# A selective scan on one core: softplus as one ScalarE operation a block, other orders on TensorE and ScalarE, loops written out

### What is the reference?

```python
xz = einsum('btc,ec->bte', xr, W_in);  xc, z = split(xz, 2)      # d_inner 512
xc = silu(causal_conv4(xc) + conv_b)
dt_in, Bm, Cm = split(einsum('btd,ed->bte', xc, W_xproj), [16, 32])
dt = softplus(einsum('btr,dr->btd', dt_in, W_dt) + b_dt)
dA = exp(dt * A)                  # 16 states
dBu = (dt * xc) * Bm
h_t = dA_t * h_{t-1} + dBu_t      # over 64 time steps
y = sum_s h * C + xc * D_skip
out = rms_norm((y * silu(z)) @ W_out.T) * ln_w + residual
```

### Which lines change?

softplus becomes one ScalarE activation a block, from PSUM into dt, for the four blocks in a row at one place of the step (v = 50), between a load of the table set "softplus" and one of the Exp and Ln set. The corrections on VectorE and the additions on GpSimd go, and with them the semaphores between them; waits for "dt corrected" become waits for "dt ready". ScalarE issues both decays of a pair ahead of the other work of that pair, where before each decay was followed by the work of its own position. TensorE takes the projection and output work of a pair ahead of the sums of that pair, where before the sums came first. Some positions in the tables move by one to nine places, and one pair multiplied by C on GpSimd moves from 13 to 14. All hardware loops are written out, with constant counts in the waits.

```diff
-XC_PE = (0, 8, 17, 25)
+XC_PE = (0, 8, 17, 26)
-Z_PE = (36, 38, 52, 57)
+Z_PE = (36, 38, 51, 57)
-DT_PE = (43, 45, 50, 54)
+DT_PE = (43, 44, 46, 46)
-XC_ACT = (5, 13, 22, 30)
+XC_ACT = (4, 13, 22, 30)
-DT_ACT = (47, 49, 54, 58)
-DT_DVE = (48, 50, 55, 59)
-OUT_DVE = (12, 20, 28, 36)
-DT_POOL = (53, 55, 4, 8)
-U_POOL = (54, 57, 6, 10)
-YG_ACT = (36, 37, 4, 5)
+DT_ACT = 50
+OUT_DVE = (13, 21, 28, 36)
+U_POOL = (50, 54, 2, 5)
+YG_ACT = (36, 37, 5, 5)
-POOL_PAIRS = (1, 4, 7, 10, 13, 18, 20, 23, 26, 29)
+POOL_PAIRS = (1, 4, 7, 10, 14, 18, 20, 23, 26, 29)
...
# TensorE, project: the third and fourth dt block
-                    elif i == 2 or (i == 3 and prologue):
-                        pe.wait_ge(s_corr, n * (2 * DK) + 2 * (i - 1))
+                    elif i >= 2:
+                        pe.wait_ge(s_dt, n * DK + (i - 1))
...
# TensorE, step
-                    if s > 1:
-                        sums(n, w)
                     for v in (2 * w, 2 * w + 1):
                         if proj:
                             project(v, n + 1, 1 - q, -1 if g is None else g + 1, False)
                         if outp:
                             output(v, n - 1, 1 - q)
-                    if w == 0 and outp:
-                        turn_back(n - 1, 1 - q, 1)
+                    if s > 1:
+                        sums(n, w)
+                    elif w == 0:
+                        if outp:
+                            turn_back(n - 1, 1 - q, 1)
...
# ScalarE, project and softplus
-                for i in steps(DT_ACT, v):
-                    act.wait_ge(s_dtf, n * DK + (i + 1))
...
-                    nc.scalar.activation(te, pbank[:, i % 2, :], ACT.Abs, bias=bdt[:, i:i + 1])
-                    nc.scalar.activation(dt_sb[:, q, i, :], pbank[:, i % 2, :], ACT.Relu,
-                                         bias=bdt[:, i:i + 1]).then_inc(s_dtm, 1)
...
-                    nc.scalar.activation(pbank[:, i % 2, :], te, ACT.Exp, scale=-1.0).then_inc(s_de, 1)
...
-                    nc.scalar.activation(tc[:, i % 2, :], pbank[:, i % 2, :], ACT.Identity, bias=1.0).then_inc(s_dp, 1)
...
-                    nc.scalar.activation(tl, pbank[:, i % 2, :], ACT.Ln, bias=1.0).then_inc(s_dl, 1)
+                if v == DT_ACT:
+                    softplus(n, q)
+
+            def softplus(n, q):
+
+                nc.scalar.preload_act_table_set("softplus")
+                for i in range(DK):
                     act.wait_ge(s_dtf, n * DK + (i + 1))
+                    nc.scalar.activation(dt_sb[:, q, i, :], pbank[:, i % 2, :], ACT.Softplus,
+                                         bias=bdt[:, i:i + 1]).then_inc(s_dt, 1)
+                exp_ln_table()
...
# ScalarE, step: both decays of the pair first
+                    for v in (2 * w, 2 * w + 1):
                         for k in steps(YG_ACT, v):
...
# GpSimd
-            def finish_dt(n, q, i):
-
-                pool.wait_ge(s_corr, n * (2 * DK) + (2 * i + 2))
-                nc.gpsimd.tensor_tensor(dt_sb[:, q, i, :], dt_sb[:, q, i, :], tc[:, i % 2, :],
-                                        ALU.add).then_inc(s_dt, 1)
...
# VectorE: project() with the two corrections of dt (and, in the prologue, the addition) is gone
-                        if proj:
-                            project(v, n + 1, False)
...
# every engine, for example TensorE
-            with pe.Fori(0, NB) as b:
+            for b in range(NB):
...
-                with pe.Fori(0, NG // 2 - 1) as p:
+                for p in range(NG // 2 - 1):
```

More of the change, by code:

```diff
@@ L137 @@
 STORE_CREDIT = 32
-DVE_LINKS = 21
 def build(nc, x, w123, b123, win_t, conv_w, conv_b, wxp, wdt_t, b_dt, a_log, d_skip, wout_t, ln_w,
@@ L198, in build @@
         rt = take(CC * GT).rearrange("p (c n) -> p c n", c=CC)
-        te = take(GT)
-        tl = take(GT)
-        tc = take(2 * GT).rearrange("p (q n) -> p q n", q=2)
         xd = take(GT)
@@ L301, in build @@
         s_dtf = sem("dt_full")
[L302 to L306, removed]
         s_dt = sem("dt_ready")
@@ L396, in strided @@
             def strided(j0, jj):
-                if isinstance(j0, int):
-                    return slice(j0 + jj, j0 + GJ, 2)
-                return bass.ds(j0 + jj, GTILES, 2)
+                return slice(j0 + jj, j0 + GJ, 2)
             for dst, src in ((ident[:], ident_d), (gavg[:], gavg_d),
@@ L417, in of_batch @@
             def of_batch(tensor, b):
-                part = tensor[b:b + 1] if isinstance(b, int) else tensor[bass.ds(b, 1)]
-                return part.rearrange("o t j c -> (o t) j c")
+                return tensor[b:b + 1].rearrange("o t j c -> (o t) j c")
             def load_x(b, chunks):
@@ L454, in batch @@
                 step(n0, 0, True)
-                with sp.Fori(0, NG // 2 - 1) as p:
+                for p in range(NG // 2 - 1):
                     n = n0 + 2 * p
@@ L474, in _ @@
             if NB > 1:
-                with sp.Fori(0, NB - 1) as b:
+                for b in range(NB - 1):
                     batch(b, False)
@@ L540, in project @@
                         if not prologue:
-                            pe.wait_ge(s_corr, n * (2 * DK))
+                            pe.wait_ge(s_dt, n * DK)
                             pe.wait_ge(s_zd, n * DK)
@@ L577, in project @@
                         pe.wait_ge(s_xdd, n + 1)
-                    elif i == 2 or (i == 3 and prologue):
-                        pe.wait_ge(s_corr, n * (2 * DK) + 2 * (i - 1))
+                    elif i >= 2:
+                        pe.wait_ge(s_dt, n * DK + (i - 1))
                     elif not prologue:
-                        pe.wait_ge(s_zd, n * DK + (2 if i == 1 else 3))
+                        pe.wait_ge(s_zd, n * DK + 2)
                     nc.tensor.matmul(pbank[:, i % 2, :], wdt[:, i * P:(i + 1) * P], xd, start=True,
@@ L592, in project @@
                     elif h == 0:
-                        pe.wait_ge(s_corr, n * (2 * DK) + (4 if i == 2 else 6))
+                        pe.wait_ge(s_dt, n * DK + DK)
                     mm = nc.tensor.matmul(pbank[:, Z_BANK[i], :], g2[:, h, i * P:(i + 1) * P], win[:, h, DI:2 * DI],
@@ L610, in output @@
                     if i == 0:
-                        pe.wait_ge(s_corr, (n + 2) * (2 * DK))
+                        pe.wait_ge(s_dt, (n + 2) * DK)
                     else:
@@ L770, in project @@
                     nc.scalar.activation(xd, pbank[:, 0, :], ACT.Copy).then_inc(s_xdd, 1)
-                for i in steps(DT_ACT, v):
-                    act.wait_ge(s_dtf, n * DK + (i + 1))
-                    if not (prologue and i == 0):
-                        act.wait_ge(s_de, n * DK + i)
-                    nc.scalar.activation(te, pbank[:, i % 2, :], ACT.Abs, bias=bdt[:, i:i + 1])
-                    nc.scalar.activation(dt_sb[:, q, i, :], pbank[:, i % 2, :], ACT.Relu,
-                                         bias=bdt[:, i:i + 1]).then_inc(s_dtm, 1)
-                    act.wait_ge(s_dtm, n * DK + (i + 1))
-                    nc.scalar.activation(pbank[:, i % 2, :], te, ACT.Exp, scale=-1.0).then_inc(s_de, 1)
-                    act.wait_ge(s_de, n * DK + (i + 1))
-                    if not (prologue and i < 2):
-                        act.wait_ge(s_dt, n * DK + (i - 1))
-                    nc.scalar.activation(tc[:, i % 2, :], pbank[:, i % 2, :], ACT.Identity, bias=1.0).then_inc(s_dp, 1)
-                    if not (prologue and i == 0):
-                        act.wait_ge(s_corr, n * (2 * DK) + 2 * i)
-                    nc.scalar.activation(tl, pbank[:, i % 2, :], ACT.Ln, bias=1.0).then_inc(s_dl, 1)
+                if v == DT_ACT:
[3 more added lines that the diff above has]
+                for i in range(DK):
+                    act.wait_ge(s_dtf, n * DK + (i + 1))
+                    nc.scalar.activation(dt_sb[:, q, i, :], pbank[:, i % 2, :], ACT.Softplus,
+                                         bias=bdt[:, i:i + 1]).then_inc(s_dt, 1)
+                exp_ln_table()
             def span(g):
-                return slice(g * GT, (g + 1) * GT) if isinstance(g, int) else bass.ds(g * GT, GT)
+                return slice(g * GT, (g + 1) * GT)
             def normalise(h, n, g):
@@ L873, in _ @@
             act.wait_ge(s_wready, 1)
-            with act.Fori(0, NB) as b:
+            for b in range(NB):
                 n0 = b * NG
@@ L891, in _ @@
                 step(n0, 0, 0, True, True, False)
-                with act.Fori(0, NG // 2 - 1) as p:
+                for p in range(NG // 2 - 1):
                     n = n0 + 2 * p
@@ L925, in project @@
             def project(v, n, q, blocks):
-                for i in steps(DT_POOL, v):
-                    if i in blocks:
-                        finish_dt(n, q, i)
                 for i in steps(U_POOL, v):
@@ L956, in step @@
                             project(v, n + 1, 1 - q, (0, 1))
-            with pool.Fori(0, NB) as b:
+            for b in range(NB):
                 n0 = b * NG
@@ L967, in _ @@
```

(17 more changed lines are left out.)

### Where does the old version spend its time?

One profiled execution on the slowest core, in us unless ns is written; L12 is line 12 of the kernel. 1 busy time (PEld: TensorE's weight loads), 2 busy tenths in 40 slices (PEclk: granted clock), 3 DMA queues, 4 the chain that ended last, 5 costly groups with the idle time before them and its releaser, 6 DMA issues.

```text
span 22027.1 us, 210912 instructions
## 1 busy us (share of the span) xinstructions
PE 13167.0 (60%) x56992; PEld 9011.7 (41%) x56992; DVE 17017.5 (77%) x12449; ACT 12188.6 (55%) x17826; POOL 14123.6 (64%) x7108
## 2 busy tenths in 40 slices
PE   4646646466464664646646466464664646646466
PEld 2434434344343443434424344243443434424344
DVE  7777777777777777777777777777777777777777
ACT  5555555555555555555555555555555555555555
POOL 4747747477474774747747477474774747747477
PEclk7878878788787887878878788787887878878788
DMA  2323323233232332323423234232342323423233
GB/s 83 124 82 125 129 79 124 83 125 129 78 124 85 124 129 77 125 85 124 130 76 125 84 124 131 76 125 83 124 132 76 125 83 125 132 77 122 85 126 122
DMA packets 1366120, 2376.86 MB, mean 108 GB/s; under 512 B 145766, under 2 KB 278758, under 8 KB 1364726
## 3 DMA queue, kind: packets, MB, share of 16 engines
q1 hardware_dynamic: 1364742, 2361.00, 33.3%
HBM read 2284.14 MB, written 76.28 MB: 107 GB/s over the span
## 4 chain that ended last, share of the span: by engine, by line
POOL 50%; issue 45%; PE 3%; ACT 1%; POOLq 1%; DVE 1%; DMA 0%; ACTq 0%; DVEq 0%; SPq 0%
POOL drive L947 34%; POOL prod L937 10%; POOL arena L919 3%; POOL arena L913 2%; PE psum L555 1%; POOL xT L963 1%; PE psum L547 1%; POOLq L946 0%; PE psum L566 0%; POOL arena L922 0%; ACT raw L762 0%; ACT psum L779 0%; ACT arena L775 0%; ACT arena L786 0%; ACT arena L776 0%
## 5 line engine op out<-in xcount | busy, mean ns | idle before, releaser
L947 POOL TENSOR_TENSOR drive<-arena 128x1024 f32<-128x1024 f32 x4096 | 9630.3, 2358 | 3666.6 <-DVE prod L1112 1976.4
L662 PE MATMUL psum<-ident,prod 128*128 128x128 f32 x32768 | 5575.3, 337 | 4585.4 <-DVE prod L1126 4486.7
L1112 DVE TENSOR_TENSOR_SCAN psum<-psum,drive 128x1024 f32<-128x1024 f32 x2816 | 6451.4, 2291 | 2249.0 <-ACT psum L850 1931.5
L850 ACT ACTIVATE psum<-arena,amat 128x512 f32<-128x512 f32 x8192 | 5376.7, 683 | 4413.7 <-DVE prod L1126 3855.7
L662 PEld LDWEIGHTS psum<-ident,prod 128*128 128x128 f32 x32768 | 4927.6, 177 | 5927.0 <-DVE prod L1126 5554.0
L1112 DVE TENSOR_TENSOR_SCAN prod<-psum,drive 128x1024 f32<-128x1024 f32 x1280 | 2923.4, 2284 | 1247.5 <-ACT psum L850 969.8
L1126 DVE TENSOR_TENSOR prod<-psum,arena 128x1024 f32<-128x1024 f32 x2816 | 3439.8, 1222 | 254.2
L937 POOL TENSOR_TENSOR prod<-prod,arena 128x1024 f32<-128x1024 f32 x1280 | 3013.1, 2354 | 0.0
L555 PE MATMUL psum<-raw,cdiag 128*128 128x512 f32 x4096 | 2189.7, 645 | 498.3 <-ACT raw L762 498.3
L963 POOL TENSOR_TENSOR xT<-xT,arena 128x512 f32<-128x512 f32 x256 | 314.4, 1276 | 3374.0 <-DVE arena L1049 3374.0
L1036 DVE CUSTOM_DVE_ANT_0 arena<-arena 128x4096 f32<-128x4096 f32 x512 | 2226.3, 4420 | 63.4 <-ACT arena L740 63.4
(11 more groups left out here) (108 smaller groups left out, 13253.9 us busy)
## 6 DMA issues: line engine op xcount, KB each, us to landing
arena<-bc_rows SPq DMA_DIRECT2D x8192, 256.0 KB, 3.5
arena<-x SPq DMA_DIRECT2D x256, 256.0 KB, 6.6
arena<-x_rows SPq DMA_DIRECT2D x128, 512.0 KB, 4.5
out<-osb SPq DMA_DIRECT2D x256, 256.0 KB, 3.8
bc_rows<-arena SPq DMA_DIRECT2D x128, 64.0 KB, 2.8
x_rows<-arena SPq DMA_DIRECT2D x128, 4.0 KB
win<-win_t SPq DMA_DIRECT2D x1, 1024.0 KB
wout<-wout_t SPq DMA_DIRECT2D x1, 512.0 KB
```

Of the source, the lines that this page charges most:

```text
L662: last = nc.tensor.matmul(ybank[:, kk, m * P:(m + 1) * P], prod[:, w % SLOTS, kk, m * P:(m + 1) * P], ident[:], start=False, stop=(w % NS ...
L850: nc.scalar.activation(hbank[:, w % 2, kk, :], dt_sb[:, q, k, :], ACT.Exp, scale=amat[:, k, s:s + 1]).then_inc(s_da, 1)
L947: nc.gpsimd.tensor_tensor(drive[:, w % 2, :, :], u_sb[:, q, 2 * half:2 * half + 2, :], b_sb[:, w % 4:w % 4 + 1, :].to_broadcast([P, 2, GT] ...
L1112: nc.vector.tensor_tensor_scan(wide(state), wide(decay), wide(drive[:, w % 2, :, :]), 0.0, ALU.mult, ALU.add).then_inc(s_h, 1)
```

### What were the times without the change?

| what | before |
|---|---|
| median of three runs | 22031.01 us |
| profiled execution | 22028.99 us, span 22027.1 us |
| VectorE busy | 17017.5 us (77%), 12449 instructions |
| GpSimd busy | 14123.6 us (64%), 7108 instructions |
| TensorE busy | 13167.0 us (60%), 56992 instructions |
| ScalarE busy | 12188.6 us (55%), 17826 instructions |
| chain that ended last | POOL 50%, issue 45%, PE 3%, ACT 1% |
| one scan (L1112) | 2291 ns into PSUM, 2284 ns into prod |
| one product by C | 1222 ns on VectorE (L1126), 2354 ns on GpSimd (L937) |
| one drive (L947, GpSimd) | 2358 ns |
| one decay of 512 (L850, ScalarE, two a pair) | 683 ns |
| mean granted TensorE clock | 0.790 |

### What was predicted before the run?

VectorE's chain of scans, fed by ScalarE's decays and GpSimd's drives, was taken to set the pace. Savings of 5.4 + 6.0 + 2.5 = 13.9 us over 128 steps gave 1,780 us, taken as about 1,680: 20,350 us, range 19,700 to 21,250.

### Did it help?

Faster: a run takes 14.8% less time than it did.

The changed kernel took 18,759.19 us (median; 18,755.86 to 18,766.04) against 22,025.14 us before: a ratio of 0.8518, 95% interval 0.8503 to 0.8532. That is 3,266 us less, nearly twice the 1,680 us forecast.

A forecast was written before the change was run, and what follows sets the result against it.

The forecast's parts named there:

- VectorE's dt work: In VectorE's scan chain: eight corrections of dt removed per step, 5.4 us a step.
- The holes of the dt blocks: Ahead of scans: 9.2 us a step of dt-block holes replaced by one softplus burst's 3.1 us, net 6.0 us.
- Decays issued ahead: ScalarE's decays issued before the projection's work: saves about a third of 7.5 us remaining waits, 2.5 us a step.
- the holes behind the two Silus: Scan waits set aside as remaining: 2 x 3.1 us a step, subtracted from the 22.9 us decay waits.
- the 7.5 us left: VectorE's remaining decay waits per step: 22.9 - 9.2 - 2 x 3.1 us; a third was expected saved.
- the sum of 13.9 us: Whole gain per step: 5.4 + 6.0 + 2.5 us, times 128 steps 1,780 us.
- TensorE's order, forecast as a risk: TensorE, held at dt blocks ahead of its sums, might delay the freeing of product buffers; no gain counted.
- The loops and the shorter first projection: Vanished loops and the shorter dt chain ahead of each batch's first step: add "a little", no size given.
- the longer burst: ScalarE's load, four softplus, load: may outlast the Silu's 3.13 us as TensorE's third dt block waits; takes some gain back.
- The strongest way to the other side: TensorE's delay plus the burst stops scans some 16 us a step instead of 3, eating the gain: near 22,150 us.

### Why was the prediction wrong: direction right, the orders mis-sized?

**The main cause.** The scans stood still because ScalarE's decays were queued behind other work of ScalarE: VectorE waited for them 22.9 us a step before and 4.1 us after, 18.8 of the 27.1 us that a step lost. Parts of the change remove these waits from two sides. ScalarE's new order issues both decays of a pair before that work, and TensorE's new order has that work's inputs ready sooner: without the new softplus the two orders gain 1,954 us (21,804 to 19,849), with it 1,567 us (20,326 to 18,759). The new softplus and its positions shorten what the decays wait behind, and take work off VectorE and GpSimd: 1,478 us without the orders, 1,090 us with them. Written-out loops gain 223 us. Together 3,266 us. The two orders are the larger part in either setting; of the single edits, ScalarE's order (804 to 1,463 us, by what else is in place) and the new softplus (1,090 to 1,478 us) are of one size, and neither is the cause by itself.

**VectorE's dt work, 5.4 us a step: right.** VectorE's busy time fell by 622 us, 4.9 us a step.

**The holes of the dt blocks, 9.2 us replaced by one of 3.1: right for the kernel as changed, in part by luck.** The hole at the four softplus averages 3.0 us there. But the forecast counted it as worth of the softplus alone, and with both orders put back it averages 6.1 us: the small hole needs ScalarE's new order. Work and holes together were forecast at 11.4 us a step for softplus; with the orders as before, softplus and its positions measured 1,478 / 128 = 11.5 us. That the sums agree so well is in part luck: the decay waits fell by 5.9 us a step there (22.2 to 16.3), as forecast, but at other places of the step too, and the waits for GpSimd's drives, which the forecast left out, fell by 1.8 us.

**Decays issued ahead, 2.5 us a step: the step that failed.** The prediction first set aside 6.2 us for the holes behind the two Silus as not touched, and then gave the order a third of the 7.5 us left, an estimate with no row under it. Alone on the kernel before, with the loops written out, ScalarE's order measured 1,463 / 128 = 11.4 us a step, the whole of the softplus forecast over again; both orders measured 12.2 us a step in the changed kernel (1,567 us). Of the 11.6 us a step by which the gain (25.5 us) exceeded the sum of 13.9 us, 9.7 lie here and 1.7 in the loops. What was overlooked can be read in ScalarE's waits in a batch of the kernel before (us in total, times, longest us):

```profile
ACT sqj L815 <- PE psum L620: 66.6, 27, 5.2
ACT arena L775 <- PE psum L582: 51.0, 21, 4.7
ACT arena L767 <- PE psum L594: 41.3, 7, 6.6
...
ACT arena L756 <- PE psum L555: 27.9, 15, 4.6
```

ScalarE runs its instructions in the order of the program, so while it waits up to 6.6 us for TensorE's output, the decay behind that wait is late too. The Silu works alike. In the kernel before, one decay of the next pair is out ahead of the load for the Silu of xc, and the other comes behind load, Silu and load, where the scan waits for it (start, us, instruction, idle before it):

```profile
777.36 0.70 ACT L850 ACTIVATE psum<-arena,amat 128x512 f32<-128x512 f32 x1
...
778.07 1.28 ACT L804 ACT_TABLE_LOAD   x1
...
779.37 1.91 ACT L804 ACTIVATE arena<-arena 128x2048 f32<-128x2048 f32 x1
...
781.30 1.28 ACT L718 ACT_TABLE_LOAD   x1
...
782.59 1.91 ACT L850 ACTIVATE psum<-arena,amat 128x512 f32<-128x512 f32 x3
...
783.40 2.30 DVE L1112 TENSOR_TENSOR_SCAN psum<-psum,drive 128x1024 f32<-128x1024 f32 x1 [3.13 <-ACT psum L850]
```

From the start of the scan that runs into the Silu of xc to the start of the next one, the mean over the middle steps was 6.25 us before, 3.03 us with ScalarE's order alone and the old softplus, and 3.03 us in the changed kernel; with ScalarE's order alone put back it was 6.07 us. At z's Silu it was 6.97 us before, 3.70 with ScalarE's order alone, 3.63 with both orders, 3.76 in the changed kernel and 6.07 with ScalarE's order put back; there a part of the hole moved to the next pair in the kernels with the old softplus (a wait of 2.0 us with ScalarE's order alone, 1.1 us with both). So of the two holes taken for fixed, ScalarE's order filled the one behind the Silu of xc by itself; of the 3.3 us behind z's Silu some 0.5 us of waiting stays in the changed kernel, but that took the other parts of the change as well.

**TensorE's order, forecast as a risk and given no gain: wrong in sign.** The products did not lack buffers: in the whole changed kernel VectorE waited 3.6 us for them. Putting this order back in the changed kernel cost 268 us, and with ScalarE's old order also in place 763 us (19,563 to 20,326). ScalarE gets what it waits for sooner: beside the new softplus and ScalarE's old order, it waited 114.4 us a batch for the output's squares and z with TensorE's old order, and 9.9 us with the new one.

**The loops and the shorter first projection, "a little": right in sign.** The loops gave 223 us, and the stretch between batches became 131 us shorter in all, a part of it by the loops; the forecast had set these off against the longer burst and come out 100 us lower. **The strongest way to the other side,** TensorE held up by the softplus and the scans stopped for 16 us in place of 3, did not happen: TensorE's wait inside the burst cost ScalarE 0.64 and 0.75 us in one step of the changed kernel's trace. Its sum did not close either: 13 us more of standing still would not have used up the 13.9 us gained, so the 22,150 us did not follow from it.

**TensorE's clock** is not what the orders gained by in the changed kernel: with ScalarE's order put back the mean granted clock was 0.840, with TensorE's 0.845, against 0.838 in the changed kernel, and both were slower than it; with both put back it was 0.830. With the old softplus it rose from 0.790 with the loops alone to 0.818 with both orders; whether that is a part of the gain there or only comes with it was not separated.

What stays open: the moved positions and the one moved pair were not run apart from the new softplus, so their share of its 1,090 to 1,478 us is not known. Nor was TensorE's order run by itself with the old softplus, so what it is worth there without ScalarE's is not known.

### What carries over to other kernels?

When a scan or another pacing operation waits for an engine that works in order, ask what stands ahead of its feed in that engine's queue, waits included, and issue the feed first; a table load and a long operation that come behind it cost nothing as far as the buffers reach (here the hole behind the Silu of xc went from 3.1 us to none, and 3.0 us stayed behind the longer run of four softplus). Price an order by the waits it takes the feed out of, not by a share of what is left over, and do not call a hole fixed because the operation that makes it is unchanged. Two edits that empty the same wait do not add: measure each with and without the other before giving one of them the credit.

### What did the runs show of the hardware and the profile?

The issue share of the chain that ended last fell from 45% to 8% when loops and register counts went, and the time by 1% (223 us): with counts in registers that share was no measure of what there was to gain.

A switch of ScalarE's table costs the load of 1,283 ns here and nothing visible beyond it: of the 848 loads between two operations in the changed kernel, nearly all start within 0.025 us of the end of the operation before, and behind 87% of them the next operation starts within 0.025 us of the load's end.

TensorE's mean granted clock rose from 0.790 to 0.838 with the same 56,992 matmuls. In two middle steps of a batch it is 0.92 and 0.91, against 0.82 to 0.87 in the steps of the kernel before other than a batch's last; between its two levels, 1.2 and 2.4 GHz, that is more time at the upper one. TensorE is busy 88 of 112 us in such a step, where before it was 93 of 138 us in the second step of a batch. The matmuls that add the products to y went from 337 to 299 ns on average.
